# A graph-attention and GRU kernel: order of the first products, float32r for the hidden-state products, z gate in three pieces

## Chip, cores and metric

One Trainium2 chip, 8 cores, one graph of the batch (1024 nodes, 128 features) on each. No core talks to another. The metric is device microseconds of the slowest core.

## What is computed

```python
def reference(x, adj, ...):
    h = relu(layernorm(x))
    x = x + attention(h, adj, ...)   # 8 heads: masked leaky-relu scores, softmax, values, output projection, sigmoid
    h = relu(layernorm(x))           # "h1" in the kernel
    return x + L1(h, ones, ...)

def L1(x, mask, ...):
    ...                                                    # x_conv: two convolutions (1 and 17 taps)
    ...                                                    # x_nmp: exp(-distance) * mask, times messages
    gi = concat([x_conv, x_nmp]) @ w_ih.T + b_ih
    gh = x @ w_hh.T + b_hh
    r = sigmoid(gi_r + gh_r)
    z = sigmoid(gi_z + gh_z)
    n = tanh(gi_n + r * gh_n)
    return (1.0 - z) * n + z * x
```

## The kernel before

Each core first normalises x, forms the weight products of the heads, transposes the normalised rows (`turn_h0`) and computes scores and values. Then it runs the attention of eight heads, in which VectorE fills a ring of score tiles and TensorE multiplies them with the values. The second layer follows: projections, a 17-tap convolution, distances, message products and the three gates of the GRU. All products of the convolution, the messages and `w_ih` are split into float32r high and low parts (three products each); those with `w_hh` are plain float32. The gates are taken in the order h, r, n, z, the sigmoid is built from tanh, and the last sum and the store go by halves of 512 columns. Each engine works through its own instructions in order, and semaphores join them; on TensorE the weight products (`kq_product`) stand ahead of the first transposes.

Of the kernel before, what the change touches and what calls it, by code (L numbers as in the profile page):

```python
# [20 lines left out]
F32 = mybir.dt.float32  # L21
# [6 lines left out]
P = 128  # L28
N, D, H, S = 1024, 128, 8, 3
T = N // P  # L30
HALF = N // 2
W = D + 1
TAPS = 17
# [4 lines left out]
HALF_SPAN = (1.0 - SLOPE) / 2  # L38
WARM_UP = 18
RING = 16  # L40
# [29 lines left out]
def build(nc, x, adj_t_in, fc_t_in, fp_in, vecs_in, late_in, raw_in, out, r_dram):  # L70
    with ExitStack() as ctx:
# [15 lines left out]
        msg_hi = sb("msg_hi", [P, T, D], F32R)  # L87
        h0_t = sb("h0_t", [P, N])
        y = sb("y", [P, T, D])
        values = [sb(f"values{i}", [P, T, W]) for i in range(2)]  # L90
        r_row = [sb(f"r_row{i}", [P, N]) for i in range(R_ROWS)]
# [28 lines left out]
        conv2_hi = sb("conv2_hi", [P, TAPS, D], F32R)  # L120
        conv2_lo = sb("conv2_lo", [P, TAPS, D], F32R)
        w_ih_hi = sb("w_ih_hi", [P, 2, 3 * D], F32R)
        w_ih_lo = sb("w_ih_lo", [P, 2, 3 * D], F32R)
# [4 lines left out]
        nmp_hi, nmp_lo = dist_l, dist_r  # L128
        x_conv_hi = sb("x_conv_hi", [P, N], F32R)
        x_conv_lo = sb("x_conv_lo", [P, N], F32R)  # L130
# [59 lines left out]
        x1_turn_ps, nmp_ps = bank_pair(6), bank_pair(6)  # L190
        gate_h_ps, gate_r_ps, gate_z_ps = bank_pair(1), bank_pair(4), bank_pair(6)
        gate_n_ps = [banks[:, 0, :], banks[:, 3, :]]

        def first_values(t):
# [47 lines left out]
        conv2_product, conv2_added = sem("conv2_product"), sem("conv2_added")  # L242
        x_conv_hi_ready, x_conv_ready = sem("x_conv_hi_ready"), sem("x_conv_ready")
        gate_h_product, gate_r_product = sem("gate_h_product"), sem("gate_r_product")
        gate_z_product, gate_n_product = sem("gate_z_product"), sem("gate_n_product")
        gh_ready, r_ready, rgh_ready = sem("gh_ready"), sem("r_ready"), sem("rgh_ready")
        z_tanh_ready, kept_half_ready, kept_ready = sem("z_tanh_ready"), sem("kept_half_ready"), sem("kept_ready")
        n_added, n_ready, step_ready = sem("n_added"), sem("n_ready"), sem("step_ready")
        step_scaled, out_ready = sem("step_scaled"), sem("out_ready")
        out_stored = [sem(f"out_stored{i}") for i in range(2)]  # L250

# [27 lines left out]
        @blk.sync  # L279
        def _(sp):  # L280
            load_x(sp, 0)
            sp.dma_start(vecs[:, 0:VEC_FIRST], vecs_in[:, 0:VEC_FIRST]).then_inc(vecs_loaded[0], 16)
            sp.dma_start(fc_t.rearrange("p h i -> p (h i)"), fc_t_in).then_inc(fc_loaded, 16)
            sp.dma_start(fp.rearrange("p h d -> p (h d)"), fp_in).then_inc(fp_loaded, 16)
            sp.dma_start(vecs[:, VEC_FIRST:], vecs_in[:, VEC_FIRST:]).then_inc(vecs_loaded[1], 16)
            for i in range(T // 2):
                sp.dma_start(adj_t[:, 2 * i:2 * i + 2, :], adj_t_in[:, 2 * i:2 * i + 2, :]).then_inc(adj_loaded[i], 16)


            sp.wait_ge(r_stored, 16)  # L290
            for h in range(1, H):
                if h >= R_ROWS:

                    sp.wait_ge(tile_filled, T * (JOB_OF_HEAD[h - R_ROWS] + 1))
                sp.dma_start(r_row[h % R_ROWS][:, :], r_dram[h:h + 1, :].to_broadcast([P, N]))\
                  .then_inc(r_loaded[h % R_ROWS], 16)
                if h == R_ROWS - 1:
                    sp.dma_start(raw, raw_in).then_inc(raw_loaded, 16)
                    sp.dma_start(late[:, :], late_in).then_inc(late_loaded, 16)
            for i in range(2):  # L300
                sp.wait_ge(out_ready, i + 1)
                sp.dma_start(half(out, i), half(out_t, i)).then_inc(out_stored[i], 16)
            for i in range(2):
                sp.wait_ge(out_stored[i], 16)

        @blk.gpsimd
        def _(pool):
# [20 lines left out]
            rstd(1, 0)  # L328
            rstd(1, 1)

        @blk.tensor
        def _(pe):
# [46 lines left out]

            pe.wait_ge(vecs_loaded[0], 16)  # L380
            pe.wait_ge(fc_loaded, 16)
            for h in range(H):
                last = pe.matmul(kq_cols[:, h, :], fc_t[:, h, :], vec("kq_w"), start=True, stop=True)  # L383
            last.then_inc(kq_product, 1)
            turn_h0(0)
            score_bias()
            first_value_weights()
# [160 lines left out]
            def hidden(g):  # L548
                return [(w_hh[:, g * D:(g + 1) * D], h1_t)]

# [13 lines left out]
            for m in range(T):  # L564
                pass_messages(m)
            pe.wait_ge(kern_ready, T)
            gate(halves(gate_h_ps), hidden(2), [], gate_h_product)
            pe.wait_ge(x_conv_ready, 2)
            gate(halves(gate_r_ps), hidden(0) + from_in(0, 0), from_in(0, 1), gate_r_product, by_halves=True)
            gate(gate_n_ps, from_in(2, 0), from_in(2, 1), gate_n_product, by_halves=True)  # L570
            gate(halves(gate_z_ps), hidden(1) + from_in(1, 0), from_in(1, 1), gate_z_product, by_halves=True)

        @blk.scalar
        def _(act):
# [5 lines left out]
            for part, (a, b) in enumerate(LN_PARTS[0]):  # L580
                act.wait_ge(ln_shift_ready, part + 1)
                for t in range((a + b) // 2, b):
                    last = act.activation(h0[:, t, :], x_in[:, t, :], ACT.Identity, bias=ln_shift[:, t:t + 1],
                                          scale=ln[0]["rstd"][:, t:t + 1])
                last.then_inc(h0_act_ready, 1)
            act.wait_ge(kq_product, 1)
            copy(w_kq, w_kq_ps).then_inc(w_kq_ready, 1)
            act.wait_ge(h0_turned, 1)
            act.activation(half(h0_t, 0), half(slot_b, 0), ACT.Relu).then_inc(h0_t_ready[0], 1)
            act.wait_ge(w_product, 1)  # L590
# [35 lines left out]
            for h in range(H):  # L626
# [10 lines left out]
                elif h == 4:  # L637
                    act.wait_ge(bout_product, 1)
                    copy(b_out[:, :], bout_ps).then_inc(b_out_ready, 1)
                    act.wait_ge(raw_loaded, 16)  # L640
                    copy(conv2_hi[:, :, :].rearrange("p k o -> p (k o)"), taps_raw).then_inc(split_hi_ready, 1)
                elif h == 5:
                    copy(w_ih_hi[:, :, :].rearrange("p i n -> p (i n)"), ih_raw).then_inc(split_hi_ready, 1)

            def tanh_y(part):
# [74 lines left out]
            for i in range(2):  # L720
                act.wait_ge(n_added, i + 1)
                act.activation(half(r_gate, i), half(r_gate, i), ACT.Tanh, bias=b_gate_in[:, 0, 2:3])\
                   .then_inc(n_ready, 1)
            for i in range(2):
                act.wait_ge(gate_z_product, i + 1)
                act.activation(half(z_gate, i), half(gate_z_ps, i), ACT.Tanh, bias=b_gate[:, 1:2], scale=0.5)\
                   .then_inc(z_tanh_ready, 1)

        @blk.vector
        def _(dve):  # L730
# [211 lines left out]
            for j in range(len(JOBS)):  # L942
# [16 lines left out]
                elif j == 4:  # L959
                    add_output_bias()  # L960
                    split_lo(1, w_ih_lo[:, :, :].rearrange("p i n -> p (i n)"), ih_raw,
                             w_ih_hi[:, :, :].rearrange("p i n -> p (i n)"))
                elif j == JOBS_DONE[0] - 1:
                    dve.wait_ge(x_half_ready, 1)
                    first_output(0)
                    normalise(1, x1, h1, 0)
# [19 lines left out]
            for i in range(2):  # L986
# [4 lines left out]
            dve.wait_ge(x1_t_ready, 1)  # L991
            dve.scalar_tensor_tensor(out=kept[:, :], in0=h1_t[:, :], scalar=0.5, in1=x1_t[:, :], op0=ALU.mult,
                                     op1=ALU.add).then_inc(kept_half_ready, 1)

# [5 lines left out]
            for i in range(2):  # L1000
                dve.wait_ge(gate_n_product, i + 1)
                dve.wait_ge(rgh_ready, i + 1)
                dve.tensor_tensor(half(r_gate, i), gate_n_ps[i], half(gh_half, i), ALU.add).then_inc(n_added, 1)
            dve.wait_ge(kept_half_ready, 1)
            for i in range(2):
                dve.wait_ge(n_ready, i + 1)
                dve.tensor_tensor(half(step, i), half(h1_t, i), half(r_gate, i), ALU.subtract).then_inc(step_ready, 1)
                dve.scalar_tensor_tensor(out=half(kept, i), in0=half(r_gate, i), scalar=0.5, in1=half(kept, i),
                                         op0=ALU.mult, op1=ALU.add).then_inc(kept_ready, 1)
            for i in range(2):  # L1010
                dve.wait_ge(z_tanh_ready, i + 1)
                dve.wait_ge(step_ready, i + 1)
                dve.tensor_tensor(half(out_t, i), half(z_gate, i), half(step, i), ALU.mult).then_inc(step_scaled, 1)  # L1013
                dve.wait_ge(step_scaled, i + 1)
                dve.wait_ge(kept_ready, i + 1)
                dve.scalar_tensor_tensor(out=half(out_t, i), in0=half(out_t, i), scalar=0.5, in1=half(kept, i),
                                         op0=ALU.mult, op1=ALU.add).then_inc(out_ready, 1)
# [82 lines left out]
```

## Time and profile before

| what | us |
|---|---|
| median of 3 runs | 218.1 (217.62 to 218.35) |
| the profiled execution's own time | 216.39 |
| its span on the slowest core | 214.6 |
| spans of the 8 cores | 212.2 to 214.6 |
| TensorE busy | 204.3 (95%) |
| VectorE busy | 162.2 (76%) |
| ScalarE busy | 70.3 (33%) |
| GpSimd busy | 7.8 (4%) |

The chain of work that ended last is followed back from the last instruction; 91% of its time is TensorE's. A float32 product is recorded as two TensorE instructions (passes), a float32r product as one. Ends of pipelined products are modelled, so their single durations overlap, and the pace is read from a stretch of them.

### The profile page before, as it was taken

The page shows a single profiled execution, that of the slowest core. Times are in us where ns is not written, and L with a number is a line of the kernel's source. Part 1 is how long each engine was busy: PE and PEld are TensorE (multiplying, and loading weights), DVE is VectorE, ACT ScalarE, POOL GpSimd, SP SyncE. Part 2 cuts the span into 40 slices and gives each one's busy share as a digit, 9 for nine tenths or more (in the row PEclk, how much of TensorE's full clock was granted, in tenths as well). Part 3 has the DMA queues.
Part 4 walks back from the last instruction along what each step waited for, and adds up shares of the span by engine and source line. Part 5 has one row for each costly group of instructions (what it writes and reads, how often), then busy time and mean ns, then how long its engine had stood idle before and what let it go on. Part 6 is the DMA issues. An engine that isn't in the chain of part 4 may idle for free.

```text
span 214.6 us, 3658 instructions; the slowest of 8 cores (212.2 to 214.6 us)
## 1 busy us (share of the span) xinstructions
PE 204.3 (95%) x1505; PEld 188.9 (88%) x1505; DVE 162.2 (76%) x300; ACT 70.3 (33%) x143; POOL 7.8 (4%) x17
## 2 busy tenths in 40 slices
PE   8698799999999999999999999999999999999990
PEld 8696799999999999999999999999777888886760
DVE  2527983999999999999996757574722599995374
ACT  2324343400400404400400400011658988844231
POOL 0420000000000000000000000002210000000000
PEclk9969999999999999999999999999999999999998
DMA  6999019520110202002000000000000000000002
GB/s 155 300 307 328 29 32 310 216 92 8 50 50 0 98 3 95 6 11 87 5 0 3 0 0 3 0 0 3 0 0 3 0 0 0 0 5 0 0 0 98
DMA packets 3120, 12.32 MB, mean 57 GB/s; under 512 B 352, under 2 KB 672, under 8 KB 2464
## 3 DMA queue, kind: packets, MB, share of 16 engines
q1 hardware_dynamic: 2880, 11.80, 17.0%
q10 hardware_dynamic: 224, 0.30, 0.4%
q8 instruction: 12, 0.20, 0.4%
q14 instruction: 4, 0.03, 0.0%
HBM read 11.53 MB, written 0.56 MB: 56 GB/s over the span
## 4 chain that ended last, share of the span: by engine, by line
PE 91%; DMA 3%; DVE 3%; issue 1%; ACT 1%; SPq 0%; DVEq 0%
PE banks L440 53%; PE banks L489 11%; PE banks L543 6%; PE banks L525 5%; PE banks L371 5%; DMA fc_t<-in_fc_t 3%; PE banks L513 2%; PE banks L459 2%; PE banks L362 1%; PE banks L383 1%; PE banks L464 1%; DVE ring L1013 1%; PE banks L342 1%; PE banks L358 1%; DVE ring L833 1%
## 5 line engine op out<-in xcount | busy, mean ns | idle before, releaser
L440 PE MATMUL banks<-values,ring 128*128 128x129 f32 x1024 | 116.3, 275 | 1.9 <-DVE ring L833 1.9
L440 PEld LDWEIGHTS banks<-values,ring 128*128 128x128 f32 x1024 | 115.2, 192 | 2.3 <-ACT values L610 2.1
L833 DVE SCALAR_TENSOR_TENSOR ring<-r_row,p_col,adj_t 128x1024 f32<-128x1024 f32 (+2 forms) x80 | 81.0, 1065 | 13.2 <-PE banks L440 8.9
L576 ACT ACTIVATE values<-v_col 128x8 f32<-128x8 f32 x8 | 1.7, 218 | 61.8 <-PE banks L371 61.2
L856 DVE SCALAR_TENSOR_TENSOR y<-banks,rden,y 128x128 f32<-128x128 f32 x64 | 17.5, 343 | 0.3
L610 ACT ACTIVATE values<-banks,v_col 128x128 f32<-128x128 f32 x64 | 17.3, 381 | 0.0
L489 PE MATMUL banks<-conv_hi 128*128 128x512 f32 x34 | 13.8, 406 | 0.0
L371 PE MATMUL banks<-w_all,h_t 128*128 128x128 f32 x112 | 13.6, 275 | 0.0
L489 PE MATMUL banks<-conv_hi,conv_lo 128*128 128x512 f32 x34 | 13.4, 395 | 0.0
L371 PEld LDWEIGHTS banks<-w_all,h_t 128*128 128x128 f32 x112 | 13.1, 192 | 0.1
L489 PE MATMUL banks<-conv_lo,conv_hi 128*128 128x512 f32 x30 | 11.8, 395 | 0.0
L917 DVE TENSOR_TENSOR ring<-ring,adj_t 128x1024 f32<-128x1024 f32 x8 | 9.8, 1220 | 1.2 <-ACT ring L703 1.2
L926 DVE TENSOR_TENSOR kern_lo_tiles<-ring,kern_hi_tiles 128x1024 fp32r<-128x1024 f32 x8 | 9.7, 1219 | 0.0
L576 ACT ACTIVATE kern_hi_tiles<-ring 128x1024 fp32r<-128x1024 f32 x8 | 8.5, 1059 | 2.7 <-DVE ring L917 2.7
L703 ACT ACTIVATE ring<-banks 128x1024 f32<-128x1024 f32 x8 | 8.1, 1016 | 1.1 <-PE banks L513 1.1
L648 ACT ACTIVATE y_tanh<-y 128x640 f32<-128x640 f32 (+1 forms) x2 | 1.3, 630 | 20.5 <-DVE y L856 20.5
L489 PEld LDWEIGHTS banks<-conv_hi 128*128 128x128 f32 x34 | 6.4, 189 | 1.3
L489 PEld LDWEIGHTS banks<-conv_hi,conv_lo 128*128 128x128 f32 x34 | 6.4, 189 | 1.3
L669 ACT ACTIVATE ring<-banks,vecs 6x640 f32<-6x640 f32 (+5 forms) x10 | 7.3, 735 | 0.1
L336 PE MATMUL banks<-ones 128*128 128x128 f32 x36 | 6.2, 351 | 1.0 <-POOL minus_half L309 1.0
L489 PEld LDWEIGHTS banks<-conv_lo,conv_hi 128*128 128x128 f32 x30 | 5.7, 189 | 1.3
L336 PEld LDWEIGHTS banks<-ones 128*128 128x128 f32 x36 | 6.0, 264 | 1.0 <-POOL minus_half L309 1.0
(151 smaller groups left out, 193.9 us busy)
## 6 DMA issues: line engine op xcount, KB each, us to landing
adj_t<-in_adj_t SPq DMA_DIRECT2D x4, 1024.0 KB, 14.9
r_row<-r_rows SPq DMA_DIRECT2D x7, 512.0 KB, 3.9
layer<-in_raw SPq DMA_DIRECT2D x1, 1472.0 KB, 11.3
fc_t<-in_fc_t SPq DMA_DIRECT2D x1, 512.0 KB, 7.1
fp<-in_fp SPq DMA_DIRECT2D x1, 512.0 KB, 8.1
out_t<-ring SPq DMA_DIRECT2D x2, 256.0 KB, 2.0
late<-in_late SPq DMA_DIRECT2D x1, 368.0 KB, 11.7
x_in<-in_x SPq DMA_DIRECT2D x1, 256.0 KB, 3.4
```

The costliest lines, as they stand in the source:

```text
L336: pe.matmul(block(slot_b, 0), ones[:, :], ones[:, :], start=True, stop=True)
L371: last = pe.matmul(block(slot_b, t), block(h0_t, t), w_val[:, h, :], start=True, stop=True)
L440: last = pe.matmul(o_block(j, i), block(scores, first + i), values[h % 2][:, t, :], start=(t == 0 and i % 3 == 0), stop=(t == T - 1), skip ...
L489: last = pe.matmul(conv2_ps[i], w[:, k, :], v[:, at], start=(k == 0 and n == 0), stop=(k == TAPS - 1 and n == 2))
L525: last = pe.matmul(half(nmp_ps, i), sent[:, m, :], half(tiles[m], i), start=(m == 0 and n == 0), stop=(m == T - 1 and n == len(terms) - 1) ...
L543: last = pe.matmul(slots[i], w, half(v, i), start=(first and n == 0), stop=ends, skip_group_check=True)
L576: return act.activation(dst, src, ACT.Copy)
L610: act.activation(values[h % 2][:, t, 0:D], first_values(t) if h == 0 else block(slot_b, t), ACT.Copy, scale=v_col[:, t, h:h + 1]).then_inc ...
L833: dve.scalar_tensor_tensor(out=ring[:, tile_slot(j, t), cols], in0=r_row[h % R_ROWS][:, cols], scalar=p_col[:, t, h:h + 1], in1=adj_t[:, t ...
L856: last = dve.scalar_tensor_tensor(out=y[:, first + i, :], in0=o_block(j, i)[:, 0:D], scalar=rden[:, i:i + 1], in1=y[:, first + i, :], op0= ...
L917: dve.tensor_tensor(kern[m], kern[m], adj_t[:, m, :], ALU.mult).then_inc(masked_ready, 1)
L926: dve.tensor_tensor(kern_lo[m], kern[m], kern_hi[m].bitcast(F32), ALU.subtract).then_inc(kern_split, 1)
```

## The change

On TensorE, `turn_h0(0)` and `score_bias()` go ahead of the wait for `fc_loaded` and the weight products, ScalarE's two copies behind them change places, and there are four more warm-up products. The products with `w_hh` become three float32r products each: GpSimd splits h1 into high and low, ScalarE and VectorE split `w_hh`. The z gate is taken in pieces of 512, 256 and 256 columns, each finished at once, and the store goes by the same pieces. `kept` no longer takes part of n: the last sum multiplies the step by (tanh - 1) instead. Some buffers share space to make room.

```diff
-WARM_UP = 18
+WARM_UP = 22
...
-        gate_h_ps, gate_r_ps, gate_z_ps = bank_pair(1), bank_pair(4), bank_pair(6)
+        gate_h_ps, gate_r_ps = bank_pair(1), bank_pair(4)
+        gate_z_pieces = [(slice(0, HALF), banks[:, 6, :]), (slice(HALF, HALF + QUARTER), banks[:, 7, 0:QUARTER]),
+                         (slice(HALF + QUARTER, N), banks[:, 1, 0:QUARTER])]
...
@@ sync
-            for i in range(2):
+            for i, (cols, _) in enumerate(gate_z_pieces):
                 sp.wait_ge(out_ready, i + 1)
-                sp.dma_start(half(out, i), half(out_t, i)).then_inc(out_stored[i], 16)
+                sp.dma_start(out[:, cols], out_t[:, cols]).then_inc(out_stored[i], 16)
...
@@ gpsimd
+            pool.wait_ge(h1_t_ready, 2)
+            pool.tensor_copy(h1_hi[:, 0:N], h1_t[:, :]).then_inc(h1_hi_ready, 1)
+            pool.wait_ge(h1_hi_ready, 1)
+            pool.tensor_tensor(h1_lo[:, 0:N], h1_t[:, :], h1_hi[:, 0:N].bitcast(F32), ALU.subtract).then_inc(h1_split, 1)
...
@@ tensor
             pe.wait_ge(vecs_loaded[0], 16)
+            turn_h0(0)
+            score_bias()
             pe.wait_ge(fc_loaded, 16)
             for h in range(H):
                 last = pe.matmul(kq_cols[:, h, :], fc_t[:, h, :], vec("kq_w"), start=True, stop=True)
             last.then_inc(kq_product, 1)
-            turn_h0(0)
-            score_bias()
             first_value_weights()
...
             def hidden(g):
-                return [(w_hh[:, g * D:(g + 1) * D], h1_t)]
+                w_hi, w_lo = w_hh_hi[:, g * D:(g + 1) * D], w_hh_lo[:, g * D:(g + 1) * D]
+                return [(w_hi, h1_hi), (w_hi, h1_lo), (w_lo, h1_hi)]
...
-            gate(halves(gate_z_ps), hidden(1) + from_in(1, 0), from_in(1, 1), gate_z_product, by_halves=True)
+            for i, (cols, slot) in enumerate(gate_z_pieces):
+                if i == 2:
+                    pe.wait_ge(gh_ready, 1)
+                terms = hidden(1) + from_in(1, 0) + from_in(1, 1)
+                for n, (w, v) in enumerate(terms):
+                    last = pe.matmul(slot, w, v[:, cols], start=(n == 0), stop=(n == len(terms) - 1))
+                last.then_inc(gate_z_product, 1)
...
@@ scalar
+            act.wait_ge(h0_turned, 1)
+            act.activation(half(h0_t, 0), half(slot_b, 0), ACT.Relu).then_inc(h0_t_ready[0], 1)
             act.wait_ge(kq_product, 1)
             copy(w_kq, w_kq_ps).then_inc(w_kq_ready, 1)
-            act.wait_ge(h0_turned, 1)
-            act.activation(half(h0_t, 0), half(slot_b, 0), ACT.Relu).then_inc(h0_t_ready[0], 1)
...
                     copy(w_ih_hi[:, :, :].rearrange("p i n -> p (i n)"), ih_raw).then_inc(split_hi_ready, 1)
+                    act.wait_ge(late_loaded, 16)
+                    copy(w_hh_hi[:, :], w_hh).then_inc(w_hh_hi_ready, 1)
...
@@ vector
+                elif j == 5:
+                    dve.wait_ge(w_hh_hi_ready, 1)
+                    dve.tensor_tensor(w_hh_lo[:, :], w_hh, w_hh_hi[:, :].bitcast(F32), ALU.subtract).then_inc(w_hh_split, 1)
...
-            dve.scalar_tensor_tensor(out=kept[:, :], in0=h1_t[:, :], scalar=0.5, in1=x1_t[:, :], op0=ALU.mult,
-                                     op1=ALU.add).then_inc(kept_half_ready, 1)
+            dve.tensor_tensor(kept[:, :], h1_t[:, :], x1_t[:, :], ALU.add).then_inc(kept_ready, 1)
...
                 dve.tensor_tensor(half(step, i), half(h1_t, i), half(r_gate, i), ALU.subtract).then_inc(step_ready, 1)
-                dve.scalar_tensor_tensor(out=half(kept, i), in0=half(r_gate, i), scalar=0.5, in1=half(kept, i),
-                                         op0=ALU.mult, op1=ALU.add).then_inc(kept_ready, 1)
-            for i in range(2):
+            dve.wait_ge(kept_ready, 1)
+            for i, (cols, _) in enumerate(gate_z_pieces):
                 dve.wait_ge(z_tanh_ready, i + 1)
-                dve.wait_ge(step_ready, i + 1)
-                dve.tensor_tensor(half(out_t, i), half(z_gate, i), half(step, i), ALU.mult).then_inc(step_scaled, 1)
+                dve.wait_ge(step_ready, 1 if i == 0 else 2)
+                dve.scalar_tensor_tensor(out=out_t[:, cols], in0=z_gate[:, cols], scalar=1.0, in1=step[:, cols],
+                                         op0=ALU.subtract, op1=ALU.mult).then_inc(step_scaled, 1)
                 dve.wait_ge(step_scaled, i + 1)
-                dve.wait_ge(kept_ready, i + 1)
-                dve.scalar_tensor_tensor(out=half(out_t, i), in0=half(out_t, i), scalar=0.5, in1=half(kept, i),
+                dve.scalar_tensor_tensor(out=out_t[:, cols], in0=out_t[:, cols], scalar=0.5, in1=kept[:, cols],
                                          op0=ALU.mult, op1=ALU.add).then_inc(out_ready, 1)
```

## Rows read from the trace of the kernel before

**Rows 1.** Timeline of the front: start us, us, engine, line, operation.

```profile
7.21 0.88 ACT L583 ACTIVATE h<-x_in,ln_shift,ln_rstd 128x128 f32<-128x128 f32 x2 [4.76 <-DVE ln_shift L746]
...
8.87 1.92 PE L383 MATMUL banks<-vecs,fc_t 128*128 128x2 f32 x16 [1.73 <-DMA fc_t<-in_fc_t]
...
10.65 0.64 PE L342 MATMUL banks<-vecs,h 128*128 128x128 f32 x4
...
12.64 3.38 PE L362 MATMUL banks<-w_all,h_t 128*128 128x144 f32 x16
...
18.78 1.95 PE L371 MATMUL banks<-w_all,h_t 128*128 128x128 f32 x16
```

**Rows 2.** Chain of waits at the end: start us, us, what.

```profile
184.86 10.92 PE banks L525 x48
195.78 12.81 PE banks L543 x45
...
211.38 0.69 DVE ring L1016
```

More of the change, by code:

```diff
@@ L31 @@
 HALF = N // 2
+QUARTER = N // 4
 W = D + 1
@@ L87, in build @@
         msg_hi = sb("msg_hi", [P, T, D], F32R)
-        h0_t = sb("h0_t", [P, N])
+        with nc.sbuf_tensor("h0_t", [P, N], F32) as h0_t:
+            pass
+        x_conv_hi = sb("x_conv_hi", [P, N], F32R)
         y = sb("y", [P, T, D])
-        values = [sb(f"values{i}", [P, T, W]) for i in range(2)]
+        with nc.sbuf_tensor("values0", [P, T, W], F32) as values0, nc.sbuf_tensor("values1", [P, T, W], F32) as values1:
+            pass
+        values = [values0, values1]
+        h1_hi, h1_lo = sb("h1_hi", [P, T * W], F32R), sb("h1_lo", [P, T * W], F32R)
         r_row = [sb(f"r_row{i}", [P, N]) for i in range(R_ROWS)]
@@ L121, in build @@
         conv2_lo = sb("conv2_lo", [P, TAPS, D], F32R)
+        w_hh_hi = sb("w_hh_hi", [P, 3 * D], F32R)
+        w_hh_lo = sb("w_hh_lo", [P, 3 * D], F32R)
         w_ih_hi = sb("w_ih_hi", [P, 2, 3 * D], F32R)
@@ L128, in build @@
         nmp_hi, nmp_lo = dist_l, dist_r
-        x_conv_hi = sb("x_conv_hi", [P, N], F32R)
         x_conv_lo = sb("x_conv_lo", [P, N], F32R)
@@ L243, in build @@
         x_conv_hi_ready, x_conv_ready = sem("x_conv_hi_ready"), sem("x_conv_ready")
+        h1_hi_ready, h1_split = sem("h1_hi_ready"), sem("h1_split")
+        w_hh_hi_ready, w_hh_split = sem("w_hh_hi_ready"), sem("w_hh_split")
         gate_h_product, gate_r_product = sem("gate_h_product"), sem("gate_r_product")
@@ L246, in build @@
         gh_ready, r_ready, rgh_ready = sem("gh_ready"), sem("r_ready"), sem("rgh_ready")
-        z_tanh_ready, kept_half_ready, kept_ready = sem("z_tanh_ready"), sem("kept_half_ready"), sem("kept_ready")
+        z_tanh_ready, kept_ready = sem("z_tanh_ready"), sem("kept_ready")
         n_added, n_ready, step_ready = sem("n_added"), sem("n_ready"), sem("step_ready")
         step_scaled, out_ready = sem("step_scaled"), sem("out_ready")
-        out_stored = [sem(f"out_stored{i}") for i in range(2)]
+        out_stored = [sem(f"out_stored{i}") for i in range(3)]
         def block(buf, t):
@@ L299, in _ @@
                     sp.dma_start(late[:, :], late_in).then_inc(late_loaded, 16)
-            for i in range(2):
+            for i, (cols, _) in enumerate(gate_z_pieces):
                 sp.wait_ge(out_ready, i + 1)
-                sp.dma_start(half(out, i), half(out_t, i)).then_inc(out_stored[i], 16)
-            for i in range(2):
+                sp.dma_start(out[:, cols], out_t[:, cols]).then_inc(out_stored[i], 16)
+            for i in range(len(gate_z_pieces)):
                 sp.wait_ge(out_stored[i], 16)
@@ L566, in _ @@
             pe.wait_ge(kern_ready, T)
+            pe.wait_ge(w_hh_split, 1)
+            pe.wait_ge(h1_split, 1)
             gate(halves(gate_h_ps), hidden(2), [], gate_h_product)
@@ L723, in _ @@
                    .then_inc(n_ready, 1)
-            for i in range(2):
+            for i, (cols, slot) in enumerate(gate_z_pieces):
                 act.wait_ge(gate_z_product, i + 1)
-                act.activation(half(z_gate, i), half(gate_z_ps, i), ACT.Tanh, bias=b_gate[:, 1:2], scale=0.5)\
-                   .then_inc(z_tanh_ready, 1)
+                act.activation(z_gate[:, cols], slot, ACT.Tanh, bias=b_gate[:, 1:2], scale=0.5).then_inc(z_tanh_ready, 1)
         @blk.vector
@@ L1003, in _ @@
                 dve.tensor_tensor(half(r_gate, i), gate_n_ps[i], half(gh_half, i), ALU.add).then_inc(n_added, 1)
-            dve.wait_ge(kept_half_ready, 1)
             for i in range(2):
@@ L1007, in _ @@
                 dve.tensor_tensor(half(step, i), half(h1_t, i), half(r_gate, i), ALU.subtract).then_inc(step_ready, 1)
-                dve.scalar_tensor_tensor(out=half(kept, i), in0=half(r_gate, i), scalar=0.5, in1=half(kept, i),
-                                         op0=ALU.mult, op1=ALU.add).then_inc(kept_ready, 1)
-            for i in range(2):
+            dve.wait_ge(kept_ready, 1)
+            for i, (cols, _) in enumerate(gate_z_pieces):
                 dve.wait_ge(z_tanh_ready, i + 1)
-                dve.wait_ge(step_ready, i + 1)
-                dve.tensor_tensor(half(out_t, i), half(z_gate, i), half(step, i), ALU.mult).then_inc(step_scaled, 1)
+                dve.wait_ge(step_ready, 1 if i == 0 else 2)
+                dve.scalar_tensor_tensor(out=out_t[:, cols], in0=z_gate[:, cols], scalar=1.0, in1=step[:, cols],
+                                         op0=ALU.subtract, op1=ALU.mult).then_inc(step_scaled, 1)
                 dve.wait_ge(step_scaled, i + 1)
-                dve.wait_ge(kept_ready, i + 1)
-                dve.scalar_tensor_tensor(out=half(out_t, i), in0=half(out_t, i), scalar=0.5, in1=half(kept, i),
+                dve.scalar_tensor_tensor(out=out_t[:, cols], in0=out_t[:, cols], scalar=0.5, in1=kept[:, cols],
                                          op0=ALU.mult, op1=ALU.add).then_inc(out_ready, 1)
```

## The prediction

> TensorE bounds the kernel almost everywhere. The change acts in two places where something else sets the order: the first 13 us and the last 17.
>
> Front. The normalised rows of the first half are there at 8.09 us (7.21 plus 0.88), yet TensorE takes the weight products first, which wait for their load until 8.87 and last 1.92; only then come the transposes, from 10.65 [rows 1]. With the transposes and the bias product moved ahead into the gap, about 0.6 us leaves this chain. The later scores ran slowly: 16 passes of 144 columns in 3.38 us, against 1.95 for 16 passes of 128 columns soon after [rows 1]. The granted clock was low here, after a gap which the four added warm-up products now fill. If the clock holds, 1.2 us more go; I give that a half, since the thin weight products still follow.
>
> End. The message products cost 10.92/48 = 0.2275 us each [rows 2]. The gate stage of 12.81 us holds 33 such and 12 float32 passes, so these cost (12.81 - 33 x 0.2275)/12 = 0.44 each [rows 2]. Twelve passes (5.3 us) become eighteen products (4.1 us): 1.2 us less. The last sum now ends 3.48 us after the chain leaves TensorE at 208.59 [rows 2]. Finishing z in pieces leaves one half-sized tanh and, behind VectorE's queue, two half-sized pairs less waiting: about 0.9 us less. VectorE loses two 0.69 us operations that mostly hid before.
>
> The new splits of h1 on GpSimd have some 35 us until they are needed. Sum: 0.6 + 1.2 + 0.9 = 2.7 us sure, 0.6 more as half of the clock's share: 3.3 us.
>
> The strongest way to slower: GpSimd's two wide operations run for 10 us or more beside VectorE's conv and distance work, hold it up past its slack, and TensorE waits at the distances: about 221 us.
>
> I predict 214.8 us, 213.3 to 216.5; chances 0.91 faster, 0.05 within 0.3%, 0.04 slower.

## The result and the profile after

| | before | after |
|---|---|---|
| median, us | 217.93 (14 runs) | 216.12 (14 runs) |
| ratio, 95% interval | | 0.9926 (0.9899 to 0.9954) |
| the profiled execution's own time, us | 216.39 | 216.49 |
| its span on the slowest core, us | 214.6 | 214.7 |
| spans of the 8 cores, us | 212.2 to 214.6 | 210.0 to 214.7 |

The change makes the kernel 0.74% faster, 1.8 us by the medians. The two profiled executions don't show it on their slowest cores; the range of the cores does. A time is about 1.8 us more than the slowest span of its execution, so what the slowest of eight cores does is what is paid for. (The ratio and the means below leave out executions of a slower state, those over 1.5% above the fastest of their kernel or with the cores of one die held back, 3 of the 14 after the change; the medians hold all.)

The page of the kernel after, for its slowest core (core 6):

```profile
span 214.7 us, 3708 instructions; the slowest of 8 cores (210.0 to 214.7 us)
...
PE 205.4 (96%) x1528; PEld 192.7 (90%) x1528; DVE 161.8 (75%) x301; ACT 70.9 (33%) x145; POOL 11.3 (5%) x19
...
PEclk9958999999999999999999999999999999999999
...
PE 90%; DVE 3%; DMA 2%; ACT 1%; issue 1%; POOL 1%; DVEq 0%; POOLq 0%
```

The timeline of the same core's front, which answers to [rows 1] (start us, us, engine, line, operation):

```profile
0.98 6.62 PE L352 MATMUL banks<-ones 128*128 128x128 f32 x44 [0.98 <-POOL minus_half L320]
...
8.76 0.88 ACT L608 ACTIVATE h<-x_in,ln_shift,ln_rstd 128x128 f32<-128x128 f32 x2 [6.31 <-DVE ln_shift L772]
...
9.78 0.63 PE L358 MATMUL banks<-vecs,h 128*128 128x128 f32 x4 [2.18 <-ACT h L608]
...
10.39 3.13 PE L401 MATMUL banks<-vecs,fc_t 128*128 128x2 f32 x16
...
15.22 3.34 PE L378 MATMUL banks<-w_all,h_t 128*128 128x144 f32 x16
...
21.32 1.95 PE L387 MATMUL banks<-w_all,h_t 128*128 128x128 f32 x16
...
25.20 3.81 PE L456 MATMUL banks<-values,ring 128*128 128x129 f32 x32 [1.93 <-DVE ring L859]
```

The transposes (L358) now stand ahead of the weight products (L401), and here they wait: the warm-up ends at 7.60 us, the normalised rows are there only at 9.64. The weight products begin at 10.39 us, 1.5 us later than in [rows 1] (core 3 of before), and run at the lower clock (3.13 us in place of 1.92). The last line is the first attention product.

The chain of waits at the end, which answers to [rows 2] (start us, us, what):

```profile
187.35 10.93 PE banks L541 x48
198.28 8.32 PE banks L559 x36
206.60 2.10 PE banks L595 x9
...
208.72 0.70 ACT ring L753
...
209.50 0.70 DVE ring L1039
...
210.84 0.43 DVE ring L1039
...
211.63 0.43 DVE ring L1039
...
212.08 0.42 DVE ring L1042
```

From the start of the gate stage to the end of the last sum it is 212.50 - 198.28 = 14.22 us, where before it was 212.07 - 195.78 = 16.29. That is 2.07 us less, where 2.1 were forecast. The store behind it is about 0.3 us shorter as well: 214.7 - 212.50 = 2.2 us to the end of the span, against 214.6 - 212.07 = 2.5.

Core by core, from the two traces (us; "rest" is the span less the start of attention):

| core | before: rows ready | weight products begin | attention begins | rest | after: warm-up ends | rows ready | attention begins | rest |
|---|---|---|---|---|---|---|---|---|
| 0 | 9.06 | 7.80 | 20.24 | 191.96 | 7.87 | 8.62 | 22.54 | 189.46 |
| 1 | 8.90 | 7.98 | 21.77 | 191.93 | 7.69 | 8.35 | 22.29 | 189.51 |
| 2 | 9.04 | 7.79 | 20.22 | 191.98 | 8.67 | 9.19 | 23.44 | 189.46 |
| 3 | 8.09 | 8.87 | 22.66 | 191.94 | 8.36 | 8.00 | 20.61 | 189.49 |
| 4 | 8.14 | 8.28 | 20.72 | 193.48 | 8.29 | 7.89 | 20.54 | 189.46 |
| 5 | 8.98 | 8.12 | 20.55 | 191.95 | 8.07 | 8.90 | 22.84 | 189.56 |
| 6 | 7.96 | 8.88 | 22.65 | 191.95 | 7.60 | 9.64 | 25.20 | 189.50 |
| 7 | 8.92 | 7.78 | 20.14 | 193.46 | 9.06 | 8.23 | 21.31 | 189.59 |

The rest is 2.45 us shorter on every core (4.0 on cores 4 and 7, where before the granted clock fell early in attention and the rest was 1.5 us longer). The start of attention is another matter: from core to core it spreads over 2.5 us before and 4.7 after. The page had shown core 3 of before, one of the two on which the weights came well after the rows. On core 0 it is the other way round, as its timeline shows:

```profile
7.80 1.92 PE L383 MATMUL banks<-vecs,fc_t 128*128 128x2 f32 x16
8.18 0.88 ACT L583 ACTIVATE h<-x_in,ln_shift,ln_rstd 128x128 f32<-128x128 f32 x2 [5.73 <-DVE ln_shift L746]
...
9.57 0.63 PE L342 MATMUL banks<-vecs,h 128*128 128x128 f32 x4
...
11.40 2.20 PE L362 MATMUL banks<-w_all,h_t 128*128 128x144 f32 x16
...
20.24 3.81 PE L440 MATMUL banks<-values,ring 128*128 128x129 f32 x32 [1.93 <-DVE ring L833]
```

The weight products fill the time in which the rows are still being made, and the clock holds: 2.20 us for the scores, not 3.38.

### The profile page after: what moved, and what is told of

It is laid out like the page before. It is cut to its first block, busy times and chain, and to the rows that moved or that the text cites. A ratio compares the mean times of both kernels' runs of the same rounds, so it can differ in the third digit from the quotient of the medians.

```text
span 214.7 us, 3708 instructions; the slowest of 8 cores (210.0 to 214.7 us)
## 1 busy us (share of the span) xinstructions
PE 205.4 (96%) x1528; PEld 192.7 (90%) x1528; DVE 161.8 (75%) x301; ACT 70.9 (33%) x145; POOL 11.3 (5%) x19
## 4 chain that ended last, share of the span: by engine, by line
PE 90%; DVE 3%; DMA 2%; ACT 1%; issue 1%; POOL 1%; DVEq 0%; POOLq 0%
PE banks L456 53%; PE banks L505 11%; PE banks L541 5%; PE banks L387 5%; PE banks L559 4%; DMA x_in<-in_x 2%; PE banks L529 2%; PE banks L475 2%; PE banks L378 1%; PE banks L401 1%; PE banks L595 1%; PE banks L480 1%; DVE ring L1039 1%; PE banks L358 1%; PE banks L374 1%
## 5 line engine op out<-in xcount | busy, mean ns | idle before, releaser
L325 POOL TENSOR_SCALAR ln_var<-ln_mv 128x4 f32<-128x4 f32 (+2 forms) x4 | 1.5, 372 | 146.0 <-DVE ln_mv L764 146.0
L675 ACT ACTIVATE y_tanh<-y 128x640 f32<-128x640 f32 (+1 forms) x2 | 1.3, 630 | 20.5 <-DVE y L882 20.5
```

## The experiments

Four kernels were timed beside the kernel before, and two more were run once each for their traces. For each of the four the ratio is given, and the mean span over all cores and runs; a difference of two mean spans is given with twice its standard error. The full change had been timed apart from the four; the kernel before took 217.93 us there and 217.9 us here. Mean spans: before 213.98 (17 runs), the full change 211.94 (11 runs), 2.04 ± 0.25 less.

**The end alone.** The front goes back to the old order and 18 warm-up products.

```diff
-WARM_UP = 22
+WARM_UP = 18
...
-            turn_h0(0)
-            score_bias()
             pe.wait_ge(fc_loaded, 16)
             for h in range(H):
                 last = pe.matmul(kq_cols[:, h, :], ...)
             last.then_inc(kq_product, 1)
+            turn_h0(0)
+            score_bias()
...  (and ScalarE's two copies in the old order)
```

> The changed kernel with the front put back: weight products ahead of the first transposes, ScalarE's two copies in their old order, 18 warm-up products. The end (float32r products with w_hh, z in three pieces, shorter last sum) stays changed. Theory A (the new order costs time in the front, because on most cores the normalised rows come later than the load of the weights, and the end alone gained 2.4 us): about 215.4 us, 1.2% under the kernel before and about 0.7 us under the full change; attention starts at 20.1 to 22.7 us as before, and the clock is lost in the front on about 3 of 8 cores, where the full change had 5. Theory B (the new order gains 0.6 us as forecast, and the small total comes from late loads and clocks drawn by chance): about 216.7 us, slower than the full change by 0.6.

Measured: 215.55 us, ratio 0.9895 (0.9838 to 0.9951); mean span 211.66 (4 runs), 0.28 ± 0.20 under the full change. This is theory A's time. The interval of the ratio still just holds B's 216.7 (0.9945 of 217.9), but the mean span, below the full change where B had 0.6 us above it, does not. Two of A's details missed: attention began at 20.5 to 24.3 us, and the clock fell in the front on 5 of 8 cores, as many as with the full change.

**The front alone.** The kernel before with the new order, ScalarE's copies changed over, and 22 warm-up products.

> The kernel before with the front's part alone: first transposes and bias product ahead of the weight products, ScalarE's copies changed over, 22 warm-up products; the end as before. Theory A: slower than the kernel before by 0.5 to 0.9 us (about 218.6), with the first weight product at 8.8 to 10.4 us on cores where it began at 7.8 to 8.3. Theory B: faster by 0.6 us (about 217.3).

Measured: 218.6 us, ratio 1.0033 (0.9993 to 1.0072); mean span 214.44 (9 runs), 0.46 ± 0.30 over the kernel before. The interval of the ratio just reaches 1, the mean span lies clear of it, and both exclude a gain of 0.6 us. The first weight product began at 8.77 to 10.43 us. Its slowest core (core 3) in the timeline:

```profile
0.98 6.97 PE L336 MATMUL banks<-ones 128*128 128x128 f32 x44 [0.98 <-POOL minus_half L309]
8.80 0.88 ACT L583 ACTIVATE h<-x_in,ln_shift,ln_rstd 128x128 f32<-128x128 f32 x2 [6.35 <-DVE ln_shift L746]
9.82 0.63 PE L342 MATMUL banks<-vecs,h 128*128 128x128 f32 x4 [1.88 <-ACT h L583]
...
10.43 2.51 PE L385 MATMUL banks<-vecs,fc_t 128*128 128x2 f32 x16
...
14.64 3.98 PE L362 MATMUL banks<-w_all,h_t 128*128 128x144 f32 x16
```

It is core 6 of the full change again: the rows come 1.7 us after the warm-up, TensorE does nothing for 1.88 us, the weight products then start at once behind the transposes, and the scores take 3.98 us.

**The old order with 22 warm-up products.** The full change with only the order put back, on TensorE and on ScalarE.

> The full change with the old order of the front (weight products first), but with its 22 warm-up products. Theory A (the order is what costs): 215.0 to 215.5 us, no slower than with 18 warm-up products, and the clock is kept on more cores than with 18. Theory C (the four added warm-up products cost, since they end after the weights have landed): about as slow as the full change, 216.1 us.

Measured: 214.47 us, ratio 0.9874 (0.9831 to 0.9918); mean span 211.54 (5 runs), 0.40 ± 0.23 under the full change and 0.12 ± 0.26 from the end alone with 18. So the order costs, and with the old order the four warm-up products don't; theory C falls, and the time lies 0.5 us under theory A's range. The intervals of the two ratios overlap (0.9899 to 0.9954 for the full change), so it is the mean span that carries this. In its profiled execution the clock fell in the front on 5 of 8 cores, no fewer than with 18.

**30 warm-up products, new order.** `WARM_UP = 30` in the full change.

> The full change, new order, with 30 warm-up products in place of 22, so that TensorE has no gap before the first transposes on any core. Theory A with the clock (the slowest core of each run is one whose clock fell to the lower level after the gap between the warm-up and the first transposes): the clock is kept on all or nearly all cores, the scores take 2.2 us on each where they took 3.1 to 3.9, attention starts near 22.3 us on all, the spans come together near 211.8 us, and the time falls to about 213.7. Rival (the clock's fall is not tied to that gap, or costs little): eight more warm-up products only delay the first transposes by about 1.4 us, about 217.3 us, with spans as wide apart as those of the full change.

Measured: 216.09 us, ratio 0.9929 (0.9901 to 0.9958). In the profiled execution what theory A said of the front came true: the scores took 2.20 us on all eight cores, attention began at 22.2 to 23.0 us, and the spans lay together, at 213.4 to 214.3. The time did not. The rest, 189.5 us in the full change, was 191.1 to 191.4 on every core. TensorE in stretches of this kernel's core 4 (stretch, us, busy us (instructions), granted clock, DMA share, GB/s):

```profile
12.00:16.00 4.00, 3.92 (x33) 1.00 1.00 307
16.00:20.00 4.00, 3.66 (x23) 1.00 0.99 326
20.00:22.00 2.00, 1.08 (x10) 1.00 0.96 307
22.00:23.00 1.00, 0.00 (x0) 1.00 0.45 180
23.00:24.00 1.00, 0.99 (x9) 0.99 0.02 8
24.00:25.00 1.00, 1.00 (x7) 0.50 0.00 0
25.00:26.00 1.00, 1.00 (x7) 0.50 0.00 0
26.00:27.00 1.00, 1.00 (x7) 0.50 0.00 0
27.00:28.00 1.00, 1.00 (x9) 0.80 0.00 0
```

The clock held through the front and fell at 24 us, after TensorE had done little in 20 to 23 us. There it slows the attention products themselves, for about 1.7 us. In this execution filling the gap moved the fall to a later place on all eight cores. Of the other eight executions only spans and mean clocks are on record, and there it was not on all: 27 of their 64 cores took 211.0 to 211.8 us at a mean granted clock of 0.995 to 1.000, the other 37 took 213.3 to 214.6 at 0.991 or 0.992. But each execution had at least two of the long ones, and the slowest core sets the time. The mean span was 212.97 us (9 runs), 1.03 ± 0.46 over the full change. Both expectations of the time fell.

**Plain float32 for w_hh.** The full change, but `hidden` gives the float32 pair again.

```diff
             def hidden(g):
-                w_hi, w_lo = w_hh_hi[...], w_hh_lo[...]
-                return [(w_hi, h1_hi), (w_hi, h1_lo), (w_lo, h1_hi)]
+                return [(w_hh[:, g * D:(g + 1) * D], h1_t)]
```

> The full change with the products of w_hh taken in plain float32 again (the splits of h1 and w_hh still run, their results unused). Read from the trace, core by core, as the stretch from the first attention product to the end of the span, which was 191.95 us in the kernel before and 189.50 after on cores whose clock was not lowered in it. Theory (the end's 2.45 us are the sum of a shorter gate stage on TensorE and a shorter tail behind it): the stretch grows by 1.0 to 1.2 us, to 190.5 to 190.7. Rival (the tail is bound by the chain of r and n on ScalarE and VectorE, and the float32r products are hidden behind it): 189.5 to 189.9.

Measured: the rest has a median of 190.34 us over the cores, 0.84 more than 189.50. That is below the 1.0 to 1.2 expected and far from the rival's near nothing. The chain of waits of its slowest core:

```profile
197.96 8.99 PE banks L559 x32
206.95 2.26 PE banks L594 x8
...
212.60 0.42 DVE ring L1041
```

11.25 us up to the end of z's first piece, against 8.32 + 2.10 = 10.42 in the full change: 0.83 us, the whole difference. What the later pieces take on TensorE is hidden behind VectorE's queue.

**z in two halves.** The full change with pieces of 512 and 512 columns.

```diff
-        gate_z_pieces = [(slice(0, HALF), banks[:, 6, :]), (slice(HALF, HALF + QUARTER), banks[:, 7, 0:QUARTER]),
-                         (slice(HALF + QUARTER, N), banks[:, 1, 0:QUARTER])]
+        gate_z_pieces = [(slice(0, HALF), banks[:, 6, :]), (slice(HALF, N), banks[:, 7, :])]
```

> The full change with the z gate and the store in two pieces of 512 columns in place of 512, 256 and 256; each piece is still finished at once, and the last sum still has one step less. The same stretch of the trace. Theory (the thinner last pieces shorten the tail behind TensorE): it grows by 0.6 to 0.9 us, to 190.1 to 190.4 (one tanh, two operations on VectorE and a store of the larger size at the end). Rival (the tail's gain comes from the order of the z products and the dropped step alone): 189.5, unchanged.

Measured: the rest has a median of 190.32 us, 0.82 more than with three pieces, as the theory said. Its one execution took 219.07 us, since on its slowest core the rows came at 9.76 us and attention began at 25.34; the rest is what was asked of it. The chain of waits there:

```profile
208.43 4.18 PE banks L594 x18
212.61 0.02 issue
212.63 0.70 ACT ring L752
...
213.35 0.70 DVE ring L1038
...
214.08 0.69 DVE ring L1041
```

With halves the last tanh and two full-sized operations stand behind all of TensorE's work; with quarters the chain leaves TensorE after the first piece and runs through VectorE. From the start of the gate stage to the end of the last sum it is 214.77 - 200.11 = 14.66 us against 14.22, and from there to the end of the span, with the store, 217.3 - 214.77 = 2.5 us against 214.7 - 212.50 = 2.2.

## Why the prediction was right in direction and half wrong in size

The forecast was 3.3 us less (1.2 in the front, 2.1 at the end), 214.8 us in all. Measured were 1.8 us less by the medians, 216.12 against 217.93, ratio 0.9926 (0.9899 to 0.9954). **The main cause of the gain is the end of the kernel: from the first attention product to the end of the span each core took 189.5 us in place of 191.95, 2.45 us less. With the changed end alone the kernel took 215.55 us, ratio 0.9895. The changed front took part of this back: with it alone the ratio was 1.0033 (0.9993 to 1.0072) and the mean span of the cores 0.46 ± 0.30 us longer.**

**The end: 2.1 us forecast, 2.45 measured. Right.** Up to the end of the last sum it was 2.07 us less, and the store behind it, which the forecast had not counted, was about 0.3 us shorter. That the sum came so near is in part luck: each of its two terms came out smaller, and something that it put at next to nothing made up for them.
- *Float32r for the w_hh products, 1.2 us forecast.* With plain float32 put back, the stretch from the first attention product on was 0.84 us longer. The count was off: the forecast set all 18 products against 12 passes, while the chain of waits leaves TensorE after z's first piece, with 15 products against 10 passes. A pass was read nearly right, as 0.44 us; in the timeline of before, six passes and one float32r product take 2.81 us from start to start (195.62 to 198.43), so a pass is (2.81 - 0.23)/6 = 0.43, and 10 x 0.43 less 15 x 0.2275 is 0.9.
- *z in pieces, 0.9 us forecast.* With z in two halves the stretch was 0.82 us longer: 0.44 up to the end of the last sum, and about 0.3 behind it, where the last store is larger.
- *What was put at next to nothing.* If the parts add up, 2.45 - 0.84 - 0.82 = 0.8 us are left for what was not run by itself: each z piece finished at once (before, the halves ended three products apart), and the two operations of 0.68 us that VectorE lost. The forecast had said that these "mostly hid". In the kernel before they do: VectorE is idle for 1.17 us before the last sum, waiting for the tanh of z. In the changed kernel it is idle for only 0.69 us there, so the two operations, 1.36 us together, would have stood in the way for about 0.7 us. That is an estimate from these two rows, the first of before, the second of after:

```profile
209.33 0.69 DVE L1013 TENSOR_TENSOR ring<-ring 128x512 f32<-128x512 f32 x1 [1.17 <-ACT ring L726]
209.50 0.69 DVE L1039 SCALAR_TENSOR_TENSOR ring<-ring 128x512 f32<-128x512 f32 x1 [0.69 <-ACT ring L753]
```

**The front: 0.6 us forecast for the order. Wrong in sign.** The step that failed is the sentence that the normalised rows are there at 8.09 us while the weights land at 8.87, so that the transposes of the rows would fill TensorE's wait for the weights. It is true of the core that the page showed and of one other. On five of the eight cores of the same execution the weight products had begun at 7.78 to 8.12 us, 0.9 to 1.3 us before the rows were ready at 8.90 to 9.06. There the old order used the wait for the rows, and the new order makes the weights wait for them. Where the clock holds, TensorE takes 3.6 us from the first product of this block (weight products, transposes, bias product) to the first score in either order (11.40 - 7.80 before, 11.78 - 8.20 after); only what starts the block differs: the weights before, the rows after. By the loads of the trace of before, the new order would start it 1.0 to 1.4 us later on five cores, at the same time on one, and 0.6 earlier on two: an estimate of 0.6 us later on average. The mean spans of three pairs of kernels showed 0.3 to 0.5, what the clock did included. With the old order put back in the changed kernel, all else kept, the time was 214.47 us against 216.12, and the mean span 0.40 ± 0.23 us shorter.

**The clock: 1.2 us at even odds. Wrong, and twice.** The gap between the warm-up and the first transposes was to be filled by four more warm-up products, and the clock to hold. The gap was filled on 3 of 8 cores, where the rows were ready before the warm-up ended; on the other five, TensorE waited 0.5 to 2.0 us for the rows, the granted clock fell from 1.00 to 0.50 for three to seven us, and attention began at 22.3 to 25.2 us, against 20.5 to 21.3 on the three. Over the four traces with the new order and 22 warm-up products (32 cores), the products of the scores ran slowly on 15 of the 17 cores whose rows came after the warm-up, and on 3 of the 15 whose rows were there before it ended. The slowest core of an execution sets the time: every core that began attention after 24.5 us had waited 1.5 us or more. The second error is that a clock held in the front would be time saved. With 30 warm-up products, in the execution that was profiled, no core waited for the rows, none lost the clock in the front, and the scores took 2.20 us on all. But then it fell at 22 to 24 us on every core, after a thin stretch ahead of attention, and from the first attention product on a core took 191.2 us in place of 189.5. In the other eight executions 27 of 64 cores were at least 1.5 us shorter than the rest, at a mean granted clock of 0.995 to 1.000 against 0.991 or 0.992, but each execution had at least two of the longer ones, and the time was 216.09 us, the same as with 22.

The Trainium skill, page "TensorE: Matmul & The Clock Gate", section "What's actually happening", gives two levels of TensorE's clock, 1.2 and 2.4 GHz. By this page of the Trainium skill, the granted 0.50 and 1.00 of these traces are those two; slices in between hold a change. The same section of the Trainium skill says that the number of slow products at a kernel's start varies from run to run. The trace agrees, here from core to core: the 44 equal passes of the warm-up began at 0.98 us and ended anywhere from 7.60 to 9.06 on the eight cores of one execution. On core 6 they went from 6 or 7 in a us to 11 or 12 at about 4 us, on core 7 only at about 7. The granted clock of the trace reads 1.00 there all along, so only the pace shows it.

**The risk named, GpSimd's splits of h1: did not come about.** They took 3.5 us, not 10, and 33 us passed before they were used, with VectorE idle while they ran:

```profile
161.36 1.04 POOL L343 CAST h_hi<-layer 128x1024 fp32r<-128x1024 f32 x1 [2.58 <-ACT layer L679]
162.48 2.41 POOL L345 TENSOR_TENSOR h_lo<-layer,h_hi 128x1024 fp32r<-128x1024 f32 x1
```

What stays open: whether the order itself changes how often the clock falls (in the front it fell on 5 of 8 cores in the trace of either order with the changed end, on 3 of 8 in the one of before; over the runs in the means, with 22 warm-up products and the changed end, a core's mean granted clock was 0.995 or more on 33 of 88 cores with the new order and on 21 of 40 with the old), and what decides on which cores it falls ahead of attention.

## What to carry to other kernels

Where an order of work depends on which of two loads lands first, read it on all cores before changing it: the slowest core of one execution is the one on which things fell out unusually, and here it showed the opposite of five of the other seven. Here the order that starts with the input that came first on most cores was the faster one. And look at the slowest core of every execution, not at the mean: with 30 warm-up products 27 of 64 cores were shorter, and nothing was gained, since each execution had others that were not. The gain at the end of the kernel was the same 2.45 us on the six cores whose clock had not fallen in that stretch before, and could be read from one trace.

## What the runs showed of the hardware

- A longer warm-up of TensorE can close one gap, and the clock falls later: with 30 warm-up products the granted clock of one core was 1.00 from 8 to 24 us, with no wait for the rows, and then 0.50 for about three and a half, after 1.08 us of work in 20 to 22 us, none in 22 to 23 and 0.99 in 23 to 24.
- The clock can fall without a wait for the rows: on a core with the changed front alone the rows were ready at 8.02 us, before the warm-up ended at 8.04; the sixteen passes of two columns for the weight products ran from 8.77 to 10.70, and the granted clock still fell to 0.50 from 12 to 15 us, so that the scores took 3.87 us. On three other cores of that execution the same passes ran, the clock stayed at 1.00, and the scores took 2.20.
- The first half of x, 256 KB, is the first transfer that each core issues, at 0.73 us; it was first used at 3.97 to 5.72 us on the eight cores of one execution, and all that the front does with the rows hangs on it.
- GpSimd took 1.04 us for a cast of 128x1024 to float32r and 2.41 us for a subtraction of the same size.
